# Conditioned residual stack: the slots of down's products, and the place of the down-weight split, in the last unit of each half

## Chip, core and metric

The kernel runs on one core of one Trainium2 chip. The metric is the time of one execution in microseconds (us). The engines are TensorE (PE, matrix products), VectorE (DVE), ScalarE (ACT), GpSimd (POOL) and SyncE (SP, which issues DMAs). Each engine works through its own queue of instructions in order, and semaphores tie the queues together.

## What is computed

The input x has 32 samples of 64 channels by 512 positions. Four layers are added to it one after another; each sample picks its weights by an index.

```python
x = x + einsum('bct,bcd->bdt', x, w0[idx_a]) + bias0[idx_a][:, :, None]     # layer 0
gate = x @ Wg + (x @ Ag[idx_a]) @ Bg[idx_a]                                  # layer 1
up   = x @ Wu + (x @ Au[idx_a]) @ Bu[idx_a]
h    = silu(gate) * up
x = x + h @ Wd + (h @ Ad[idx_a]) @ Bd[idx_a]
x = x + x @ W2.T + ((x @ A2[idx_b].T) @ B2[idx_b].T) * scal[idx_b]           # layer 2
x = x + einsum('bct,bcd->bdt', x, w3[idx_c])                                 # layer 3
```

FEAT is 512, the hidden width 2048, the rank of the adapters 16.

## The kernel before

Everything is float32. A product is made of three products of split values: each operand is split into a high part (a rounded copy, written by ACT) and a low part (the value less the high part, written by DVE), and PE multiplies high by high, high by low and low by high. So each tensor that PE reads needs an activation of ACT and then a subtraction of DVE.

Layer 1 runs in two halves of 1024 rows each (8 pairs of samples). A half has UNITS = 8 units, and a unit handles 256 hidden columns, so there are 16 units, 0 to 15; the last units of the halves are 7 and 15. A unit has a gate window and an up window. In each of them the four blocks of a 2 x 2 split product are made by seven partial products (a Strassen scheme): `p1`, `p6`, `p5`, then `c11_product`, `c21_product` and `c12_product`, with the adapter's product (`lora`) in between. DVE adds the partial results (`sum_u2` to `sum_c12`), and `gated` multiplies the up block by the silu of the gate block. There are four hidden blocks in a unit: `hs[f, t]`, with f the half of the hidden columns and t the half of the rows. `hs_high` (ACT) and `hs_low` (DVE) split them: (0, 0) and (1, 0) for the first half of the rows, (1, 1) and (0, 1) for the second. The block (1, 0) comes out of `sum_c21`.

The down projection of a unit is 8 tiles `down(unit, j)`: each of them six products of `hs` and the split weights `wds`, into one of two PSUM banks `psD`. Two tiles and one `ranks` (the adapter's products with `ads`, 4 of them) make one `downs(unit, at)`, at = 0 to 3; in the profile it is a row of 12 products on L1474 and one of 4 on L1483. DVE adds each tile to `X1` (`evict`, L1017). `down(unit, j)` waits for the eviction of tile j - 2, and `down(unit, 0)` also for the first split of `wds` and for `hs_low(unit, 1, 0)`.

The `downs` of a unit are done during the next unit, in four slots that `down_slots` gives: behind `c11_product` and `c21_product` of the gate window, and behind `c11_product` and `c21_product` of the up window. The `downs` of unit 7 and unit 15 have no such next unit: they come directly behind `c12_product`, those of unit 7 between the adapters' input products of the second half (L1353), those of unit 15 between transposes of layer 2's weights (`table`, L1583).

The split of the down weights is `wd_high` (ACT, L589, two activations of `RD` into `wds`) and `wd_low` (DVE, L960, two subtractions); that of the selected adapter weights is `ad_high` (L595) and `ad_low` (L965). `wd_high(unit)` waits for its load and for the last product of `down` of the unit before, since `wds` has one buffer. In units that have a next one in the same half they are done in the next gate window. In units 7 and 15 ACT does them at the end of the up window. At the turn between the halves (unit 7) the queues also hold splits and sums of x for the second half: `xc_high` and `xc_low` (L535, L882), `t1_sum` (L902), and GpSimd copies the selected adapter tables (`select_a`, L419), the first of which waits for `sum_c21`.

The order of each queue is written out by hand. The lines that `wd_high` and `wd_low` consist of:

```python
act.wait_ge(s_dld, 16 * (unit + 1))
if unit:
    act.wait_ge(s_down, HP * unit)
for f in range(2):
    nc.scalar.activation(wds[:, f, 0, :], RD[:, f, :], ACT.Copy).then_inc(s_wdh, 1)
```

```python
for f in range(2):
    dve.wait_ge(s_wdh, 2 * unit + f + 1)
    nc.vector.tensor_tensor(wds[:, f, 1, :], RD[:, f, :], wds[:, f, 0, :].bitcast(f32), ALU.subtract).then_inc(s_wdl, 1)
```

Of the kernel before, what the change touches and what calls it, by code (L numbers as in the profile page):

```python
# [5 lines left out]
def conditioned_residual_stack(nc, x, idx_a, bias0, idx_b, idx_c, w0, wg, wu, wd, ag, bg, au, bu, ad, bd,  # L6
# [20 lines left out]
    UNITS = FT // 2  # L27
# [16 lines left out]
    with ctx:  # L44
# [136 lines left out]
        def down_slots(unit):  # L181

            if unit % UNITS == 0:
                return [[], [], [], []]
            return [[], [0], [1, 2], [3]] if unit == 1 else [[0], [1], [2], [3]]


        s_idx = [sem(f"s_idx{n}") for n in range(3)]
# [38 lines left out]
        with nc.Block() as block:  # L227
# [271 lines left out]
            def _(act):  # L499
# [91 lines left out]
                def ad_high(unit):  # L591
                    act.wait_ge(s_adsel, unit + 1)
                    if unit:
                        act.wait_ge(s_rank, 4 * unit)
                    nc.scalar.activation(ads[:, :, :, 0, :], adsel[:, :, :, :], ACT.Copy).then_inc(s_adh, 1)  # L595
# [51 lines left out]
                def up_window(unit):  # L647
                    n, i = 2 * unit + 1, unit % UNITS
                    turn = unit == UNITS - 1
                    silu(unit, 2 * unit, 1, 3)  # L650
                    p1_copy(n)
                    if turn:
                        xc_high(1, B11)
                    b_high(2 * unit + 1, 1)
                    if unit + 1 < ALL and not turn:
                        g_high(unit + 1)
                    if unit == 0:
                        x1_bias(HP + 4)
                        xr_copy(HP + 3)
                        x1_bias(HP + 5)  # L660
                        xr_copy(HP + 4)
                    hs_high(unit, 0, 0, 1)
                    if turn:
                        xc_high(1, B21)
                        xc_high(1, T3)
                    hs_high(unit, 1, 0, 3)
                    if unit == 0:
                        x1_bias(HP + 6)
                        xr_copy(HP + 5)
                        x1_bias(HP + 7)  # L670
                    if unit + 1 < ALL and not turn:
                        b_high(2 * unit + 2, 0)
                    hs_high(unit, 1, 1, 2)
                    if unit == 0:
                        xr_copy(HP + 6)
                        xr_copy(HP + 7)
                    if turn:
                        xc_high(1, T2)
                    if i == UNITS - 1:
                        wd_high(unit)  # L680
                        ad_high(unit)


                act.wait_ge(s_nothing, 1)
# [109 lines left out]
            def _(dve):  # L794
# [272 lines left out]
                def up_window(unit):  # L1067
                    n, i = 2 * unit + 1, unit % UNITS
                    slots = down_slots(unit)
                    turn = unit == UNITS - 1  # L1070
                    sum_c12(n - 1, hid[:, 1, :])
                    if unit + 1 < ALL and not turn:
                        g_combine(unit + 1)
                    b_low(2 * unit + 1, 1)
                    sum_u2(n)
                    if unit + 1 < ALL and not turn:
                        w_low(G, unit + 1)
                    if turn:
                        xc_low(1, B11)
                        t2_sum(1)  # L1080
                    gated(unit, n, 0, 1, 0)
                    sum_u3(n)
                    sum_half22(n, tmp[:, 3, :], 1)
                    hs_low(unit, 0, 0, 1)
                    evicts(unit, slots[2], 0)
                    evicts(unit, slots[2], 1)
                    sum_c22(n, tmp[:, 3, :])
                    gated(unit, n, 3, 2, 2)
                    if turn:
                        xc_low(1, B21)  # L1090
                    sum_c21(n, tmp[:, 2, :])
                    gated(unit, n, 2, 3, 3)
                    evicts(unit, slots[3], 0)
                    hs_low(unit, 1, 0, 2)
                    evicts(unit, slots[3], 1)
                    if turn:
                        xc_low(1, T3)
                    if unit + 1 < ALL and not turn:
                        b_low(2 * unit + 2, 0)
                    hs_low(unit, 1, 1, 3)  # L1100
                    if unit == 2:
                        t3_sum(1)
                        layer3_zeros()
                        offsets(1, 2)
                    if turn:
                        t1_sum(1)
# [48 lines left out]
                for unit in range(ALL):  # L1155
                    gate_window(unit)
                    up_window(unit)
                    if unit == UNITS - 1:
                        n = 2 * unit + 1
                        wd_low(unit)  # L1160
                        sum_c12(n, tmp[:, 1, :])
                        gated(unit, n, 1, 4, 4)
                        ad_low(unit)
                        hs_low(unit, 0, 1, 4)
                        evict(unit, 0)
                        evict(unit, 1)
# [24 lines left out]
                        u_own(1, 3)  # L1191
                        ud_mask(0)
                        b_low(2 * unit + 2, 0)
                wd_low(ALL - 1)

                def table_low(n):
                    dve.wait_ge(s_th, n + 1)
# [56 lines left out]
                n, unit = LASTP, ALL - 1  # L1254
                sum_c12(n, tmp[:, 1, :])
                gated(unit, n, 1, 4, 4)
                ad_low(unit)
                hs_low(unit, 0, 1, 4)
                ud_low(0)
                evict(unit, 0)  # L1260
# [456 lines left out]
```

## Time and profile before

| | us |
|---|---|
| median of 3 runs | 766.35 |
| lowest and highest | 765.55, 767.71 |
| profiled execution | 767.69 |
| its span, first to last instruction | 765.9 |
| PE busy | 727.8 (95%) |
| DVE busy | 601.1 (78%) |
| ACT busy | 284.8 (37%) |
| POOL busy | 255.3 (33%) |

A unit in the middle of a half takes 17.94 us (from one of its sets of products to the same of the next), and PE has no idle time in it. A row of a timeline gives the start, the length, the engine, the line, the operation with its output and input, and how many instructions were merged into it; in brackets is the idle time of the engine ahead of it and what ended that. Where PE goes from one row to the next without a wait, the rows overlap by 0.1 to 0.2 us, since products are pipelined.

### The profile page before, as it was taken

The numbers are of one execution on the slowest core, as the hardware profiler recorded it, in microseconds if no ns is written. First come the engines' busy times: TensorE is split into PE (matmuls) and PEld (weight loads), VectorE is DVE, ScalarE is ACT, GpSimd is POOL, SyncE is SP. The second block draws the span as 40 slices with busy tenths as digits, with TensorE's granted clock in tenths as the row PEclk, the third lists the DMA queues.
The fourth block names the chain that finished last, engine by engine and source line by source line (L and its number), as shares of the span: only waits on it lengthen the run. The fifth ranks groups of instructions, "written<-read, shape, count | busy, mean of one in ns | idle before, by whom it ended". The sixth has DMA issues, their size and how long they took to land.

```text
span 765.9 us, 10652 instructions
## 1 busy us (share of the span) xinstructions
PE 727.8 (95%) x3626; PEld 606.9 (79%) x3626; DVE 601.1 (78%) x1010; ACT 284.8 (37%) x508; POOL 255.3 (33%) x489
## 2 busy tenths in 40 slices
PE   6779889999999999989899999999999999899997
PEld 4547678888888888878778888888888888788886
DVE  7975768797878778799898979787888877766675
ACT  3445523333424333434353334242434333134232
POOL 4724231515223232350327162534425231241100
PEclk9979999999999999999999999999999999999999
DMA  7366520313212121203723232221212061212112
GB/s 209 87 81 194 164 80 29 104 37 108 83 56 83 55 84 56 83 27 111 248 59 109 71 103 73 70 86 58 89 55 85 28 192 32 79 29 70 42 55 83
DMA packets 65941, 66.02 MB, mean 86 GB/s; under 512 B 31712, under 2 KB 48096, under 8 KB 65888
## 3 DMA queue, kind: packets, MB, share of 16 engines
q1 hardware_dynamic: 57248, 45.92, 19.9%
q0 software_dynamic: 7296, 19.41, 8.7%
q8 instruction: 29, 0.48, 0.2%
q10 hardware_dynamic: 1344, 0.02, 0.1%
q14 instruction: 24, 0.20, 0.1%
HBM read 56.94 MB, written 8.39 MB: 85 GB/s over the span
## 4 chain that ended last, share of the span: by engine, by line
PE 84%; DVE 10%; issue 2%; ACT 2%; DMA 1%; POOLq 0%; POOL 0%; ACTq 0%; DVEq 0%
PE bank L1376 36%; PE bank L1474 22%; PE bank L1384 7%; PE bank L1633 6%; PE bank L1483 4%; PE bank L1622 2%; PE bank L1326 1%; PE bank L1599 1%; PE bank L1639 1%; DVE XC L882 1%; PE bank L1650 1%; PE bank L1611 1%; DVE hid L1001 1%; PE bank L1353 1%; DVE hs L1007 1%
## 5 line engine op out<-in xcount | busy, mean ns | idle before, releaser
L1376 PE MATMUL bank<-XC,WC 128*128 128x512 f32 x1344 | 332.9, 394 | 6.7 <-DVE tmp L975 2.2
L1376 PEld LDWEIGHTS bank<-XC,WC 128*128 128x128 f32 x1344 | 245.5, 190 | 54.8 <-issue 4.7
L1474 PE MATMUL bank<-wds,hs 128*128 128x512 f32 x768 | 187.6, 394 | 6.6 <-DVE X L1017 3.3
L1474 PEld LDWEIGHTS bank<-wds,hs 128*128 128x128 f32 x768 | 142.9, 190 | 35.8 <-DVE wds L960 3.8
L398 POOL DMA_INDIRECT BR<-in_L_cond_Bu_dram,boffs x64 | 71.9, 1124 | 265.7 <-DVE BL L954 251.1
L398 POOL DMA_INDIRECT BR<-in_L_cond_Bg_dram,boffs x64 | 76.1, 1189 | 95.2 <-DVE BL L954 80.2
L620 ACT ACTIVATE hs<-hid 128x512 fp32r<-128x512 f32 x64 | 40.3, 630 | 164.4 <-DVE hid L1001 111.4
L1017 DVE TENSOR_TENSOR X<-bank,X 128x512 f32<-128x512 f32 x128 | 86.5, 686 | 17.5 <-PE bank L1474 15.3
L614 ACT ACTIVATE hid<-hid 128x512 f32<-128x512 f32 x48 | 30.4, 633 | 148.4 <-DVE hid L984 75.9
L1384 PEld LDWEIGHTS bank<-UT,BL 128*128 128x128 f32 x512 | 76.4, 190 | 10.0 <-issue 2.1
L1384 PE MATMUL bank<-UT,BL 128*128 128x256 f32 x512 | 81.9, 283 | 1.3 <-ACT hid L611 1.3
L954 DVE TENSOR_TENSOR BL<-BR,BL 128x512 fp32r<-128x512 f32 x64 | 44.2, 690 | 19.1 <-ACT BL L582 19.1
L1007 DVE TENSOR_TENSOR hs<-hid,hs 128x512 fp32r<-128x512 f32 x64 | 44.1, 689 | 8.7 <-ACT hs L620 7.1
L1633 PE MATMUL bank<-XC 128*128 128x512 f32 x192 | 46.9, 393 | 0.0
L432 POOL COPY adsel<-ad_raw 128x32 f32 x256 | 44.2, 221 | 0.1
L1483 PEld LDWEIGHTS bank<-hs,ads 128*128 128x128 f32 x256 | 39.0, 189 | 5.8 <-DVE ads L965 1.0
L1633 PEld LDWEIGHTS bank<-XC 128*128 128x128 f32 x192 | 35.5, 188 | 7.1
L1483 PE MATMUL bank<-hs,ads 128*128 128x256 f32 x256 | 40.9, 282 | 0.3 <-DVE ads L965 0.3
L582 ACT ACTIVATE BL<-BR 128x512 fp32r<-128x512 f32 x64 | 39.7, 620 | 1.0 <-DMA BR<-in_L_cond_Bu_dram,boffs 1.0
L932 DVE TENSOR_TENSOR WC<-SC,WC 128x1024 fp32r<-128x1024 f32 x32 | 39.0, 1220 | 0.0
L548 ACT ACTIVATE WC<-SC 128x1024 fp32r<-128x1024 f32 x32 | 33.6, 1049 | 11.2 <-DVE SC L919 11.2
L1001 DVE TENSOR_TENSOR hid<-tmp,hid 128x512 f32<-128x512 f32 x48 | 33.2, 692 | 5.0
(152 smaller groups left out, 827.9 us busy)
## 6 DMA issues: line engine op xcount, KB each, us to landing
RW<-in_L_cond_Wg_dram SPq DMA_DIRECT2D x16, 512.0 KB, 4.4
RW<-in_L_cond_Wu_dram SPq DMA_DIRECT2D x16, 512.0 KB, 5.1
RD<-in_L_cond_Wd_dram SPq DMA_DIRECT2D x16, 512.0 KB, 3.5
out_dram<-XR SPq DMA_DIRECT2D x16, 256.0 KB, 2.0
X<-in_x_dram SPq DMA_DIRECT2D x8, 256.0 KB, 6.2
udp<-in_x_dram SPq DMA_DIRECT2D x8, 256.0 KB, 4.5
x1park<-RD SPq DMA_DIRECT2D x8, 256.0 KB, 4.2
x2park<-X SPq DMA_DIRECT2D x8, 256.0 KB, 2.5
```

The source lines that it names most:

```text
L398: nc.gpsimd.indirect_dma_start(BR[:, q, :], None, rows, bass.IndirectOffsetOnAxis(boffs[:, at:at + 1].bitcast(u32), 0), element_offset=i * ...
L432: last = nc.gpsimd.tensor_copy(adsel[:, :, n // DS, n % DS * RANK:(n % DS + 1) * RANK], ad_raw[:, 2 * i:2 * i + 2, bass.ds(col, RANK)])
L620: nc.scalar.activation(hs[:, f, 0, t * 512:(t + 1) * 512], hid[:, 2 * f + t, :], ACT.Copy).then_inc(s_hh, 1)
L954: nc.vector.tensor_tensor(BL[:, 1, at, :], BR[:, at, :], BL[:, 0, at, :].bitcast(f32), ALU.subtract).then_inc(s_bl, 1)
L1001: nc.vector.tensor_tensor(hid[:, block_, :], tmp[:, {3: 3, 2: 2, 1: 1}[block_], :], hid[:, block_, :], ALU.mult).then_inc(s_hid, 1)
L1007: nc.vector.tensor_tensor(hs[:, f, 1, at], hid[:, 2 * f + t, :], hs[:, f, 0, at].bitcast(f32), ALU.subtract).then_inc(s_hl, 1)
L1017: nc.vector.tensor_tensor(X1[:, j, :], psD[j % 2][:, :], X1[:, j, :], ALU.add).then_inc(s_evict, 1)
L1376: last = nc.tensor.matmul(psum[:, :], WC[:, t, left, a, k, :], XC[:, right, b, k, :], start=(first and k == 0 and n == 0), stop=(k == 1 an ...
L1384: last = nc.tensor.matmul(psum[:, q * QT:(q + 1) * QT], BL[:, a, 2 * tok + q, f * P:(f + 1) * P], UT[:, j, (2 * tok + q) * QT:(2 * tok + q ...
L1474: last = nc.tensor.matmul(psD[j % 2][:, :], hs[:, f, a, j * P:(j + 1) * P], wds[:, f, b, :], start=(f == 0 and n == 0), stop=(f == 1 and n ...
L1483: last = nc.tensor.matmul(psR[q // 2][:, q % 2 * QT:(q % 2 + 1) * QT], ads[:, f, q, :, :].rearrange("p a m -> p (a m)"), hs[:, f, b, q * Q ...
L1633: nc.tensor.matmul(psD[q][:, :], x2t[d % 2][:, a, k, q * P:(q + 1) * P], W2T[:, b, k, :], start=(k == 0 and n == 0), stop=False)
```

## The change

Three things change, all in units 7 and 15 alone.

1. `down_slots` puts the quads 2 and 3 of the unit before both into the third slot (behind `c11_product` of the up window) and leaves the fourth empty. PE and the evictions on DVE both go by it.
2. On ACT `wd_high(unit)` and `ad_high(unit)` move from the end of the up window to the place between `hs_high(unit, 1, 0)` and `hs_high(unit, 1, 1)`.
3. On DVE `wd_low(unit)` and `ad_low(unit)` move from behind the up window (`wd_low` ahead of `sum_c12`, `ad_low` behind the last `gated`) to the place directly behind `gated` order 3, ahead of `hs_low(unit, 1, 0)`.

```diff
--- before.py
+++ after.py
@@ -182,7 +182,10 @@
 
             if unit % UNITS == 0:
                 return [[], [], [], []]
-            return [[], [0], [1, 2], [3]] if unit == 1 else [[0], [1], [2], [3]]
+            if unit == 1:
+                return [[], [0], [1, 2], [3]]
+
+            return [[0], [1], [2, 3], []] if unit % UNITS == UNITS - 1 else [[0], [1], [2], [3]]
 
 
         s_idx = [sem(f"s_idx{n}") for n in range(3)]
@@ -670,15 +673,15 @@
                         x1_bias(HP + 7)
                     if unit + 1 < ALL and not turn:
                         b_high(2 * unit + 2, 0)
+                    if i == UNITS - 1:
+                        wd_high(unit)
+                        ad_high(unit)
                     hs_high(unit, 1, 1, 2)
                     if unit == 0:
                         xr_copy(HP + 6)
                         xr_copy(HP + 7)
                     if turn:
                         xc_high(1, T2)
-                    if i == UNITS - 1:
-                        wd_high(unit)
-                        ad_high(unit)
 
 
                 act.wait_ge(s_nothing, 1)
@@ -1090,6 +1093,9 @@
                         xc_low(1, B21)
                     sum_c21(n, tmp[:, 2, :])
                     gated(unit, n, 2, 3, 3)
+                    if unit % UNITS == UNITS - 1:
+                        wd_low(unit)
+                        ad_low(unit)
                     evicts(unit, slots[3], 0)
                     hs_low(unit, 1, 0, 2)
                     evicts(unit, slots[3], 1)
@@ -1157,10 +1163,8 @@
                     up_window(unit)
                     if unit == UNITS - 1:
                         n = 2 * unit + 1
-                        wd_low(unit)
                         sum_c12(n, tmp[:, 1, :])
                         gated(unit, n, 1, 4, 4)
-                        ad_low(unit)
                         hs_low(unit, 0, 1, 4)
                         evict(unit, 0)
                         evict(unit, 1)
@@ -1191,7 +1195,6 @@
                         u_own(1, 3)
                         ud_mask(0)
                         b_low(2 * unit + 2, 0)
-                wd_low(ALL - 1)
 
                 def table_low(n):
                     dve.wait_ge(s_th, n + 1)
@@ -1254,7 +1257,6 @@
                 n, unit = LASTP, ALL - 1
                 sum_c12(n, tmp[:, 1, :])
                 gated(unit, n, 1, 4, 4)
-                ad_low(unit)
                 hs_low(unit, 0, 1, 4)
                 ud_low(0)
                 evict(unit, 0)
```

PE, end of unit 7. Before, from the first `c11_product` rows of the up window to the first `downs` of unit 7:

```order
L1376 MATMUL bank<-XC,WC 128x512 x6
L1474 MATMUL bank<-wds,hs 128x512 x12
L1483 MATMUL bank<-hs,ads 128x256 x4
L1384 MATMUL bank<-UT,BL 128x256 x4
L1376 MATMUL bank<-XC,WC 128x512 x6
L1384 MATMUL bank<-UT,BL 128x256 x4
L1474 MATMUL bank<-wds,hs 128x512 x12
L1483 MATMUL bank<-hs,ads 128x256 x4
L1376 MATMUL bank<-XC,WC 128x512 x6
L1384 MATMUL bank<-UT,BL 128x256 x4
L1474 MATMUL bank<-wds,hs 128x512 x12
```

Now:

```order
L1378 MATMUL bank<-XC,WC 128x512 x6
L1476 MATMUL bank<-wds,hs 128x512 x12
L1485 MATMUL bank<-hs,ads 128x256 x4
L1476 MATMUL bank<-wds,hs 128x512 x12
L1485 MATMUL bank<-hs,ads 128x256 x4
L1386 MATMUL bank<-UT,BL 128x256 x4
L1378 MATMUL bank<-XC,WC 128x512 x6
L1386 MATMUL bank<-UT,BL 128x256 x4
L1378 MATMUL bank<-XC,WC 128x512 x6
L1386 MATMUL bank<-UT,BL 128x256 x4
L1476 MATMUL bank<-wds,hs 128x512 x12
```

The second set of 12 and 4 (`downs(6, 3)`) has moved ahead of `c21_product` (L1384, L1376, L1384 in the first, L1386, L1378, L1386 in the second).

DVE, end of unit 7, from `sum_c21` on (L988 before, L991 now). L1017/L1020 is an eviction, L1007/L1010 `hs_low`, L1001/L1004 `gated`, L882/L885 `xc_low`, L902/L905 `t1_sum`. Before:

```order
L988 TENSOR_TENSOR tmp<-bank,tmp 128x512
L1001 TENSOR_TENSOR hid<-tmp,hid 128x512
L1017 TENSOR_TENSOR X<-bank,X 128x512
L1007 TENSOR_TENSOR hs<-hid,hs 128x512
L1017 TENSOR_TENSOR X<-bank,X 128x512
L882 TENSOR_TENSOR XC<-XR,XC 128x1024
L1007 TENSOR_TENSOR hs<-hid,hs 128x512
L902 TENSOR_TENSOR XR<-XR 128x2x512
L960 TENSOR_TENSOR wds<-RD,wds 128x512 x2
L992 TENSOR_TENSOR tmp<-bank,tmp 128x512
L1001 TENSOR_TENSOR hid<-tmp,hid 128x512
L965 TENSOR_TENSOR ads<-adsel,ads 128x8x64
```

Now:

```order
L991 TENSOR_TENSOR tmp<-bank,tmp 128x512
L1004 TENSOR_TENSOR hid<-tmp,hid 128x512
L963 TENSOR_TENSOR wds<-RD,wds 128x512 x2
L968 TENSOR_TENSOR ads<-adsel,ads 128x8x64
L1010 TENSOR_TENSOR hs<-hid,hs 128x512
L885 TENSOR_TENSOR XC<-XR,XC 128x1024
L1010 TENSOR_TENSOR hs<-hid,hs 128x512
L905 TENSOR_TENSOR XR<-XR 128x2x512
L995 TENSOR_TENSOR tmp<-bank,tmp 128x512
L1004 TENSOR_TENSOR hid<-tmp,hid 128x512
L1010 TENSOR_TENSOR hs<-hid,hs 128x512
```

The splits of `wds` and `ads` stand ahead of `hs_low` of block (1, 0) where they stood behind `t1_sum` and behind the last `gated`; both evictions in this piece have moved to an earlier place.

ACT, end of unit 7, from `hs_high` of block (0, 0) on. Before:

```order
L620 ACTIVATE hs<-hid 128x512
L535 ACTIVATE XC<-XR 128x1024 x2
L620 ACTIVATE hs<-hid 128x512 x2
L535 ACTIVATE XC<-XR 128x1024
L589 ACTIVATE wds<-RD 128x512 x2
L595 ACTIVATE ads<-adsel 128x8x64
L620 ACTIVATE hs<-hid 128x512
```

Now:

```order
L623 ACTIVATE hs<-hid 128x512
L538 ACTIVATE XC<-XR 128x1024 x2
L623 ACTIVATE hs<-hid 128x512
L592 ACTIVATE wds<-RD 128x512 x2
L598 ACTIVATE ads<-adsel 128x8x64
L623 ACTIVATE hs<-hid 128x512
L538 ACTIVATE XC<-XR 128x1024
L623 ACTIVATE hs<-hid 128x512
```

The splits have moved up by two places, and both stay behind `hs_high` of block (1, 0), the second L620 before and the second L623 now.

## Rows read from the trace of the kernel before

**Rows 1.** The page: the span, and the chain that ended last, by engine.

```profile
span 765.9 us, 10652 instructions
...
PE 84%; DVE 10%; issue 2%; ACT 2%; DMA 1%; POOLq 0%; POOL 0%; ACTq 0%; DVEq 0%
```

**Rows 2.** The waits of PE over the whole span: us in total, times, longest.

```profile
PE bank L1474 <- DVE X L1017: 3.3, 2, 2.2
PE bank L1474 <- DVE wds L960: 3.3, 2, 3.0
```

**Rows 3.** Timeline of PE, end of unit 7: start us, us, engine, line, what.

```profile
335.65 2.91 PE L1474 MATMUL bank<-wds,hs 128*128 128x512 f32 x12
...
338.87 1.55 PE L1376 MATMUL bank<-XC,WC 128*128 128x512 f32 x6
...
343.89 4.60 PE L1474 MATMUL bank<-wds,hs 128*128 128x512 f32 x12 [3.00 <-DVE wds L960]
...
348.80 2.89 PE L1474 MATMUL bank<-wds,hs 128*128 128x512 f32 x12
```

**Rows 4.** Timeline of DVE over the same stretch.

```profile
332.67 1.28 DVE L1017 TENSOR_TENSOR X<-bank,X 128x512 f32<-128x512 f32 x2
334.06 0.69 DVE L984 TENSOR_TENSOR tmp<-bank,tmp 128x512 f32<-128x512 f32 x1
...
337.39 0.69 DVE L1001 TENSOR_TENSOR hid<-tmp,hid 128x512 f32<-128x512 f32 x1
...
340.01 1.21 DVE L882 TENSOR_TENSOR XC<-XR,XC 128x1024 fp32r<-128x1024 f32 x1
...
341.84 1.30 DVE L902 TENSOR_TENSOR XR<-XR 128x1024 f32<-128x1024 f32 x1
343.07 1.47 DVE L960 TENSOR_TENSOR wds<-RD,wds 128x512 fp32r<-128x512 f32 x2
...
345.24 0.69 DVE L1001 TENSOR_TENSOR hid<-tmp,hid 128x512 f32<-128x512 f32 x1
...
347.23 0.68 DVE L1017 TENSOR_TENSOR X<-bank,X 128x512 f32<-128x512 f32 x1
```

**Rows 5.** Timeline of ACT over the same stretch.

```profile
338.12 0.63 ACT L620 ACTIVATE hs<-hid 128x512 fp32r<-128x512 f32 x1 [4.72 <-DVE hid L1001]
...
340.62 1.13 ACT L589 ACTIVATE wds<-RD 128x512 fp32r<-128x512 f32 x2
341.66 0.61 ACT L595 ACTIVATE ads<-adsel 128x512 fp32r<-128x512 f32 x1
```

**Rows 6.** Windows of half a microsecond, PE: busy, then the granted clock (PEclk).

```profile
344.40:344.90 0.50, 0.50 (x3) 0.54 0.00 0
...
347.40:347.90 0.50, 0.50 (x3) 0.55 0.00 0
```

**Rows 7.** Timeline of PE, end of unit 15 and start of the tail.

```profile
645.94 3.01 PE L1474 MATMUL bank<-wds,hs 128*128 128x512 f32 x12 [0.26 <-DVE wds L960]
...
649.26 1.04 PE L1583 MATMUL bank<-ident,RW 128*128 128x128 f32 x8
651.41 3.02 PE L1474 MATMUL bank<-wds,hs 128*128 128x512 f32 x12 [1.11 <-DVE X L1017]
```

**Rows 8.** Timeline of DVE over that stretch.

```profile
641.44 0.69 DVE L1001 TENSOR_TENSOR hid<-tmp,hid 128x512 f32<-128x512 f32 x1
...
648.58 0.69 DVE L1007 TENSOR_TENSOR hs<-hid,hs 128x512 fp32r<-128x512 f32 x1
...
650.67 1.28 DVE L1017 TENSOR_TENSOR X<-bank,X 128x512 f32<-128x512 f32 x2
```

**Rows 9.** Splits (L960) and copies (L419): ns min/median/max; then GpSimd's timeline, unit 7.

```profile
L960 DVE TENSOR_TENSOR wds<-RD,wds x32: 680/684/772, 87.6 to 645.8; 128x512 fp32r<-128x512 f32 x32
...
L419 POOL COPY tmp<-RW x32: 279/289/1313, 15.6 to 347.7; 128x128 f32 x32
...
337.57 7.11 POOL L419 COPY tmp<-RW 128x128 f32 x12 [5.28 <-DVE tmp L988]
```

## The prediction

> **What bounds the kernel now.** I read the page first: 84% of the chain that ended last is TensorE (PE) and 10% VectorE (DVE) [rows 1]. So a change counts only where PE idles, or comes to idle. The waits of PE [rows 2] name the two idle times that this change is about: `down`'s products waiting for the split weights (`wds`, 3.00 us at unit 7 and 0.26 us at unit 15), and `down`'s products waiting for an eviction of `psD` (X; one of the two is 1.11 us, the other 2.2 us and early in the program). Then the timelines of PE, DVE and ACT around the end of unit 7 [rows 3 to 5] and of unit 15 [rows 7, 8]. At unit 7 PE stands still until 343.89, and its next twelve products take 4.60 us, where twelve that also start from a standstill take 3.02 us at 651.41: 1.58 us more. The granted clock reads 0.54 and 0.55 at both ends of that stretch [rows 6], the 1.2 GHz level. So this one wait costs 3.00 + 1.58 = 4.6 us, and the `wds` split is what ends it. Who is last there is the question: `down(unit, 0)` waits for the split weights and also for `hs_low(unit, 1, 0)`, the low part of the hidden block that `gated` order 3 makes out of `sum_c21`. Before, that `hs_low` was long done, and the split stood six instructions of DVE behind that `gated`'s own, as the rows of order above show.
>
> **The part on PE: `downs(unit - 1, 3)` goes ahead of `c21_product`.** Nothing is added: the set of 12 + 4 products takes 338.87 - 335.65 = 3.22 us [rows 3], and PE reaches the end of `c12_product` at the same moment as before (about 340.9, and 645.7 at unit 15). But `c21_product` ends 3.22 us later, and what comes out of it is later by as much. Before, 3.22 us of `downs` and then `c12_product` stood between the end of `c21_product` and `down(unit, 0)`; now only `c12_product` does. Evictions do not hold the moved set up: the first of them runs at 332.67 and is done at about 333.4 [rows 4], when the set would start. At unit 7 the row of DVE instructions from `sum_c22` (334.06) to the end of the third `gated` (337.39 + 0.69 = 338.08) [rows 4] has no eviction in it before or after, so it shifts as it stands: 338.08 + 3.22 = 341.30. At unit 15 the same `gated` ends at 641.44 + 0.69 = 642.13 [rows 8], and now at 645.35.
>
> **The part on ACT and DVE: the splits move up, but only to a place behind that `gated`.** On ACT `wd_high` now stands behind `hs_high(unit, 1, 0)`, which waits for it. After `gated` ends: 0.04 us, then `hs_high`; the next one of this size begins 0.54 us after; the first `wds` activation lasts 0.61, from the 1.13 for two and 0.61 for `ads` [rows 5]. That is 1.19 us. On DVE the queue is now `wd_low` (two), `ad_low`, `hs_low(unit, 1, 0)`. Two instructions of 512 elements back to back take 1.28 us where one takes 0.69, so 0.60 from start to start [rows 4]. The first `wd_low` starts 1.21 after the `gated`, `hs_low` 3 x 0.60 = 1.80 later, and ends after 0.69; with 0.04 to PE it is 3.74 us. So `down(unit, 0)` starts at 341.30 + 3.74 = 345.04 at unit 7 (before: 343.89) and at 645.35 + 3.74 = 649.09 at unit 15 (before: 645.94) [rows 3, 7]. The stall does not go; it changes its releaser from the split to `hs_low`, because the split and `ads` now stand ahead of `hs_low` in DVE's queue, and because `hs_low`'s input is late. PE idles some 4.1 us and 3.4 us, where it idled 3.00 and 0.26.
>
> **What is late next, unit 7.** `down(7, 2)` needs the eviction of block 0, which DVE gives only after the rest of its row. From the start of `hs_low(7, 1, 0)` at 344.31: 0.60 to `xc_low` of T3, 1.13 to `hs_low(7, 1, 1)`, 0.70 to `t1_sum`, 1.23 to `sum_c12` (before, the split stood there, from 341.84 to 343.07), 0.79 to `gated` (343.07 to 345.24 less 1.38 for the split), so `gated` starts at 348.76; the eviction of block 0 starts 1.99 behind it as before (345.24 to 347.23) [rows 4], at 350.75, and is done at 351.43. Before it was done at 347.91, 0.9 us before PE asked for it. So PE begins the next twelve products at 351.46, and from a standstill they take 3.02: end 354.48. Before: 348.80 + 2.89 = 351.69 [rows 3]. That is 2.8 us. The slow clock hides in it: 345.04 + 4.60 and 0.47 for `ranks` (3.22 less 2.75) is 350.1. I add 0.3 for GpSimd's copies of the adapter tables, which run beside DVE there: the two splits of unit 7 take 1.47 us together beside them, the longest split of all (772 ns) against a median of 684 [rows 4, 9], so 0.09 for each of four instructions up to the start of `down`. The bounds are 0 and 0.5 (six instructions). Unit 7: 3.1 us.
>
> A rule of the Trainium skill would make more of those copies (SBUF — State Buffer, "Who interferes with whom"): a DVE instruction with two SBUF inputs and a GpSimd instruction that reads SBUF exclude each other, and the second blocks until the first is done. By it the later splits can each wait for a whole copy; the rows show 0.09 us each, and the delay is on GpSimd's side, whose copies range from 279 to 1313 ns [rows 9]. By the rule read at its worst the time is that of the fourth rival, by the rows it is my sum.
>
> **What is late next, unit 15.** There is no `xc_low` and no `t1_sum`. `hs_low(15, 1, 0)` starts at 648.36, `hs_low(15, 1, 1)` 648.96, `sum_c12` 649.56, `gated` 650.35 to 651.04, `hs_high` 0.67 with its start, `hs_low(15, 0, 1)` 651.73. The eviction stood 650.67 - 648.58 = 2.09 behind that one [rows 8], so 653.82, done 654.50. PE itself: from 645.94 to the end of the first eight table transposes, 649.26 + 1.04 = 650.30, are 4.36 us [rows 7]; from 649.09 that gives 653.45 at full clock, and 655.03 with the slow stretch of unit 7 (1.58). I take the slow stretch, since the idle time is longer (3.4 us) than the one that had it (3.00). Then nothing waits, and twelve products that follow others without a wait add 2.75 (2.89 less the 0.14 by which such rows overlap), so they end at 657.8, against 654.43 before [rows 7]: 3.4 us. At full clock the eviction decides: 654.54 + 3.02 is 3.1 us later. Were all twelve products slow (5.5 us instead of 4.60), it is 4.3.
>
> **The rest.** Behind both places the chain is PE and DVE alone, so the delays add up and stay. DMA queues: SP's next weight loads wait for the same `wd_low`, which is later or earlier by 3 us at most, and are needed some 20 us later. GpSimd's table copies start 3.2 us later (they wait for `sum_c21`) and are needed at 350 for `a_sum`, which itself moves on. These cost nothing. If that cover were gone, the table copies would cost up to their 3.2 us less the 2.8 by which everything else is late, 0.4 us.
>
> **Sum.** 3.1 + 3.4 = 6.5 us. The profiled execution: span 765.9 [rows 1], 772.4 after; with what lies around it 767.69, 774.2 after. Against the median of the runs, 766.35: **772.8 us**. Bounds of the terms: 2.8 + 3.1 = 5.9 to 3.3 + 4.3 = 7.6.
>
> **Rivals.**
> 1. *It does what it says, and the time falls.* The split is done under `c12_product`, and `down(unit, 0)` finds all ready. Then 3.00 + 1.58 at unit 7 and 0.26 at unit 15 go: 4.8 us, 761.5. It decides by one thing: whether `hs_low(unit, 1, 0)` ends before 340.9 (645.7). For it: the split was last in the trace. Against it: the input of that `hs_low` is there at 341.30 (645.35) alone. 0.03.
> 2. *Only the last unit counts.* The second half is entered over x, table and weight work of DVE, and PE's delay there is taken up by waits: then 3.4 alone, 769.8. For it: 10% of the chain is DVE's [rows 1], so that a delay of PE alone could be taken up. Against it: DVE is late by as much, since its evictions wait for the delayed products. 0.08.
> 3. *No change.* Both stalls hide, or the gain at one place pays the loss at the other: 766.4. It would need unit 7's wait to vanish while unit 15 loses 3 to 4 us. 0.04.
> 4. *Whole copies in the way of DVE.* Seven two-input instructions of unit 7 each stand behind a copy of about 0.6 us (7.11 us for twelve in that stretch, 0.59 each [rows 9]): 4.3 in place of 0.3, 776.8. 0.04.
>
> **Chances.** My forecast has 0.81. The range is the terms' bounds widened by the spread of single runs (765.55 to 767.71, up to 1.4 from the median), 770.9 to 775.4, and reaches down toward the second rival: 770.2 to 775.4. A measurement of this kernel tells about 0.3%, 2.3 us, from no change. Faster 0.03 (rival 1), within it 0.04 (rival 3), slower 0.93 (forecast, rivals 2 and 4).
>
> **What would show it.** In the new profile: PE's row for `down` of units 7 and 15 with an idle time of 4 and 3.4 us, released by `hs_low`, not by the split; `wd_high` starting just after `hs_high(unit, 1, 0)`; a granted clock near 0.5 after both; a second idle time at unit 7 of about 1 us that an eviction ends; everything up to unit 7's third slot unchanged. It is wrong if `down(7, 0)` starts before 343.9, if the clock stays up after either stall (0.3 less), or if the delay of 3 us behind unit 7 is gone by unit 9.

## The result, and the profile after

| | before | after |
|---|---|---|
| median, us | 766.50 (765.55 to 767.71, 4 runs) | 774.51 (774.23 to 775.80, 4 runs) |
| ratio, 95% interval | | 1.0107 (1.0088 to 1.0126) |
| profiled execution, us | 767.69 | 774.75 |
| its span, us | 765.9 | 772.9 |

The change costs 8.0 us; 6.5 were forecast. Since the time up to unit 7 differs by 1 to 2 us from one execution to the next (320.7 to 322.8 us in the traces here), spans mislead by as much. I cut each trace at three rows of PE that every kernel here has: the row of 24 products (`p1`, `p6`, `p5` and the first six of `c11`) of the up window in units 7, 8 and 15. **Turn** is from unit 7's row to unit 8's, **tail** is from unit 15's row to the end of the span. What lies between is 246.8 us in every trace.

| | up to unit 7's row | turn | between | tail |
|---|---|---|---|---|
| before | 322.79 | 58.00 | 246.80 | 138.31 |
| after | 321.66 | 61.86 | 246.80 | 142.58 |

So the turn costs 3.9 us and the tail 4.3, 8.1 together, beside the 8.0 between the medians; the span's own 7.0 are these less the 1.1 by which this execution started sooner.

The page of after, and the waits of PE:

```profile
span 772.9 us, 10652 instructions
...
PE 84%; DVE 11%; issue 2%; ACT 2%; DMA 1%; SPq 0%; ACTq 0%; DVEq 0%
```

```profile
PE bank L1476 <- issue: 8.0, 2, 4.5
...
PE bank L1476 <- DVE X L1020: 3.1, 2, 2.2
```

In place of the waits for `wds` of 3.00 and 0.26 us and of the 1.11 us for an eviction [rows 2] stand 8.0 us in two waits that the profile puts down to no releaser ("issue"), and 0.9 us for an eviction (3.1 less the early 2.2). PE, end of unit 7:

```profile
335.61 0.64 PE L1386 MATMUL bank<-UT,BL 128*128 128x256 f32 x4
...
337.95 1.55 PE L1378 MATMUL bank<-XC,WC 128*128 128x512 f32 x6
...
344.47 5.46 PE L1476 MATMUL bank<-wds,hs 128*128 128x512 f32 x12 [4.50 <-issue]
...
351.42 3.00 PE L1476 MATMUL bank<-wds,hs 128*128 128x512 f32 x12 [0.89 <-DVE X L1020]
```

This answers to [rows 3]. The products of `downs(7, 0)` start 22.81 us behind unit 7's row of 24 (344.47 - 321.66), before 21.10 (343.89 - 322.79). They take 5.46 us instead of 4.60, and the next set waits 0.89 us more. DVE in the same place:

```profile
336.36 0.69 DVE L987 TENSOR_TENSOR tmp<-bank,tmp 128x512 f32<-128x512 f32 x1 [0.33 <-PE bank L1386]
...
339.69 0.69 DVE L1004 TENSOR_TENSOR hid<-tmp,hid 128x512 f32<-128x512 f32 x1
341.60 1.39 DVE L963 TENSOR_TENSOR wds<-RD,wds 128x512 fp32r<-128x512 f32 x2 [1.22 <-ACT wds L592]
342.91 0.77 DVE L968 TENSOR_TENSOR ads<-adsel,ads 128x512 fp32r<-128x512 f32 x1
343.60 0.77 DVE L1010 TENSOR_TENSOR hs<-hid,hs 128x512 fp32r<-128x512 f32 x1
...
346.22 1.30 DVE L905 TENSOR_TENSOR XR<-XR 128x1024 f32<-128x1024 f32 x1
347.45 0.68 DVE L995 TENSOR_TENSOR tmp<-bank,tmp 128x512 f32<-128x512 f32 x1
348.58 0.69 DVE L1004 TENSOR_TENSOR hid<-tmp,hid 128x512 f32<-128x512 f32 x1 [0.46 <-DVE tmp L995]
...
350.69 1.27 DVE L1020 TENSOR_TENSOR X<-bank,X 128x512 f32<-128x512 f32 x2
```

This answers to [rows 4]. Behind the third `gated` (339.69) DVE idles 1.22 us for ScalarE's split, then come the splits of `wds` and `ads`, and `hs_low` of block (1, 0) at 343.60. It ends at 344.37, and PE starts 0.10 later: the "issue" wait is the wait for `hs_low`. ScalarE:

```profile
340.42 0.63 ACT L623 ACTIVATE hs<-hid 128x512 fp32r<-128x512 f32 x1 [8.15 <-DVE hid L1004]
340.95 1.13 ACT L592 ACTIVATE wds<-RD 128x512 fp32r<-128x512 f32 x2
```

The split follows `hs_high` by 0.53 us. The granted clock (last but two of the columns) while the twelve products ran:

```profile
345.00:345.50 0.50, 0.50 (x3) 0.50 0.00 0
...
349.50:350.00 0.50, 0.50 (x4) 0.50 0.00 0
350.00:350.50 0.50, 0.50 (x4) 0.89 0.00 0
```

Half speed for the whole set, against 3.5 us of it before [rows 6]. Unit 15, PE and then DVE:

```profile
651.91 5.46 PE L1476 MATMUL bank<-wds,hs 128*128 128x512 f32 x12 [3.48 <-issue]
...
657.71 1.04 PE L1585 MATMUL bank<-ident,RW 128*128 128x128 f32 x8
658.50 3.01 PE L1476 MATMUL bank<-wds,hs 128*128 128x512 f32 x12
```

```profile
651.12 1.29 DVE L1010 TENSOR_TENSOR hs<-hid,hs 128x512 fp32r<-128x512 f32 x2
...
656.59 1.50 DVE L1020 TENSOR_TENSOR X<-bank,X 128x512 f32<-128x512 f32 x2
```

These answer to [rows 7, 8]. The eviction of block 0 is done at about 657.28, and PE comes to `downs(15, 1)` only at 658.50, held by its own slow set and not by the eviction.

### The profile page after: what moved, and what is told of

It is laid out like the page before. It is cut to its first block, busy times and chain, and to the rows that moved or that the text cites. A ratio compares the mean times of both kernels' runs of the same rounds, so it can differ in the third digit from the quotient of the medians.

```text
span 772.9 us, 10652 instructions
## 1 busy us (share of the span) xinstructions
PE 731.1 (95%) x3626; PEld 610.4 (79%) x3626; DVE 601.5 (78%) x1010; ACT 284.7 (37%) x508; POOL 257.4 (33%) x489
## 4 chain that ended last, share of the span: by engine, by line
PE 84%; DVE 11%; issue 2%; ACT 2%; DMA 1%; SPq 0%; ACTq 0%; DVEq 0%
PE bank L1378 36%; PE bank L1476 22%; PE bank L1386 7%; PE bank L1635 6%; PE bank L1485 4%; PE bank L1624 2%; PE bank L1601 1%; PE bank L1328 1%; PE bank L1641 1%; DVE XC L885 1%; PE bank L1652 1%; PE bank L1613 1%; DVE hid L1004 1%; PE bank L1355 1%; DVE hs L1010 1%
## 5 line engine op out<-in xcount | busy, mean ns | idle before, releaser
L1378 PE MATMUL bank<-XC,WC 128*128 128x512 f32 x1344 | 332.6, 394 | 6.4 <-DVE tmp L978 2.2
L1378 PEld LDWEIGHTS bank<-XC,WC 128*128 128x128 f32 x1344 | 245.4, 190 | 54.3 <-issue 4.0
L1476 PE MATMUL bank<-wds,hs 128*128 128x512 f32 x768 | 191.0, 399 | 11.1 <-issue 8.0
L1476 PEld LDWEIGHTS bank<-wds,hs 128*128 128x128 f32 x768 | 145.0, 192 | 41.1 <-issue 8.3
L401 POOL DMA_INDIRECT BR<-in_L_cond_Bu_dram,boffs x64 | 73.8, 1154 | 262.6 <-DVE BL L957 248.0
L623 ACT ACTIVATE hs<-hid 128x512 fp32r<-128x512 f32 x64 | 40.3, 629 | 172.4 <-DVE hid L1004 120.9
L1020 DVE TENSOR_TENSOR X<-bank,X 128x512 f32<-128x512 f32 x128 | 86.5, 686 | 20.6 <-PE bank L1476 18.3
L1386 PEld LDWEIGHTS bank<-UT,BL 128*128 128x128 f32 x512 | 76.4, 190 | 9.9 <-issue 2.0
L1386 PE MATMUL bank<-UT,BL 128*128 128x256 f32 x512 | 81.9, 282 | 1.3 <-ACT hid L614 1.3
L1010 DVE TENSOR_TENSOR hs<-hid,hs 128x512 fp32r<-128x512 f32 x64 | 44.2, 692 | 9.2 <-ACT hs L623 8.1
L435 POOL COPY adsel<-ad_raw 128x32 f32 x256 | 46.0, 228 | 0.1
L1004 DVE TENSOR_TENSOR hid<-tmp,hid 128x512 f32<-128x512 f32 x48 | 33.2, 693 | 5.3 <-DVE tmp L995 0.5
```

The costliest lines, as they stand in the source:

```text
L401: nc.gpsimd.indirect_dma_start(BR[:, q, :], None, rows, bass.IndirectOffsetOnAxis(boffs[:, at:at + 1].bitcast(u32), 0), element_offset=i * ...
L435: last = nc.gpsimd.tensor_copy(adsel[:, :, n // DS, n % DS * RANK:(n % DS + 1) * RANK], ad_raw[:, 2 * i:2 * i + 2, bass.ds(col, RANK)])
L623: nc.scalar.activation(hs[:, f, 0, t * 512:(t + 1) * 512], hid[:, 2 * f + t, :], ACT.Copy).then_inc(s_hh, 1)
L1004: nc.vector.tensor_tensor(hid[:, block_, :], tmp[:, {3: 3, 2: 2, 1: 1}[block_], :], hid[:, block_, :], ALU.mult).then_inc(s_hid, 1)
L1010: nc.vector.tensor_tensor(hs[:, f, 1, at], hid[:, 2 * f + t, :], hs[:, f, 0, at].bitcast(f32), ALU.subtract).then_inc(s_hl, 1)
L1020: nc.vector.tensor_tensor(X1[:, j, :], psD[j % 2][:, :], X1[:, j, :], ALU.add).then_inc(s_evict, 1)
```

## The experiments

All changes are in units 7 and 15. Times are medians, with the ratio to the kernel before, which was measured beside each group of four rows; turn and tail are from the one trace of each run.

| run | median | ratio (95%) | turn | tail |
|---|---|---|---|---|
| slots alone | 773.01 | 1.0080 (1.0055 to 1.0105) | 62.19 | 140.59 |
| split alone | 772.08 | 1.0068 (1.0044 to 1.0093) | 61.91 | 140.17 |
| ScalarE's split first | 773.41 | 1.0086 (1.0057 to 1.0115) | 62.27 | 140.38 |
| `hs_low` first | 776.52 | 1.0127 (1.0090 to 1.0164) | 64.11 | 140.92 |
| after, zeros in first waits | 776.33 | 1.0123 (1.0105 to 1.0141) | 64.60 | 141.47 |
| before, zeros at unit 7 | 766.07 | 0.9984 (0.9975 to 0.9993) | 57.30 | 138.31 |
| before, eviction first in tail | 765.21 | 0.9976 (0.9966 to 0.9986) | 58.03 | 136.90 |
| early eviction, both ends | 763.82 | 0.9954 (0.9937 to 0.9970) | 56.35 | 136.37 |
| after, zeros in all waits | 774.31 | 1.0092 (1.0069 to 1.0114) | 61.91 | 141.46 |
| ScalarE's split first, zeros | 772.04 | 1.0076 (1.0051 to 1.0100) | 60.68 | 140.11 |
| few copies | 773.69 | 1.0084 (1.0060 to 1.0107) | 61.20 | 141.55 |
| x work late | 774.96 | 1.0108 (1.0086 to 1.0129) | 60.96 | 141.67 |

### The two halves of the change, one at a time

Slots alone:

```diff
+            return [[0], [1], [2, 3], []] if unit % UNITS == UNITS - 1 else [[0], [1], [2], [3]]
```

> The kernel before with the moved slots alone; the split of the down weights stays where it was. Theory Q (what ends the wait of down's products is hs_low of block (1, 0), late because its input comes 3.2 us later): the third gated ends 3.2 us later than before at units 7 and 15, the first products of down start about 2.5 us later at unit 7 and 2.0 us later at unit 15, in all some +5.4 us on 766.5, 771.9. Theory S (only the new place of the split costs, since it stands behind hs_high on ScalarE): no change, 766.5.

```profile
345.97 5.49 PE L1477 MATMUL bank<-wds,hs 128*128 128x512 f32 x12 [5.71 <-DVE wds L963]
...
651.32 4.60 PE L1477 MATMUL bank<-wds,hs 128*128 128x512 f32 x12 [2.31 <-DVE wds L963]
```

```profile
341.37 0.70 DVE L1010 TENSOR_TENSOR hs<-hid,hs 128x512 fp32r<-128x512 f32 x1 [0.70 <-ACT hs L623]
...
345.14 1.46 DVE L963 TENSOR_TENSOR wds<-RD,wds 128x512 fp32r<-128x512 f32 x2
```

The times of theory Q hold: unit 7's set starts 24.05 us behind its row of 24 (345.97 - 321.92), 2.95 later than before, and unit 15's 20.41 (651.32 - 630.91), 2.06 later. Theory S falls. The releaser that theory Q names does not hold here: `hs_low` of (1, 0) ends at 342.07, 3.9 us before PE starts, and PE still waits for the split, as in before. What the slots make late is all that DVE does behind the third `gated` (3.46 us later at unit 7), and the split stands in that row. The sum is 6.5 us in the two stretches against 5.4 expected. At unit 7 the slow set took 5.49 us instead of 4.60, which with its `ranks` is 1.2 us that nothing hides; and the clock fell at unit 15 too, where PE had idled 2.31 us.

Split alone (the slots of before put back into the changed kernel):

> The changed kernel with the slots of before: the split alone is moved. Theory Q: ScalarE's first split waits for the last product of the moved set and starts at about the time of before less 2 us, VectorE waits for it with hs_low of (1, 0) and an eviction queued behind; unit 7's down starts 1.4 us earlier and at full clock, but the eviction of its block 0 is late, +1.5 us there; unit 15 +1.7 us; 769.7. Theory S: nearly the whole 8.0 us of the change, 774.5. If the slots alone cost (a third view): 766.5 or less.

```profile
341.24 3.00 PE L1473 MATMUL bank<-wds,hs 128*128 128x512 f32 x12 [1.99 <-DVE hs L1007]
...
348.50 5.44 PE L1473 MATMUL bank<-wds,hs 128*128 128x512 f32 x12 [3.79 <-DVE X L1017]
```

The start of `down` is 1.0 us earlier (20.09 against 21.10, where 1.4 was expected) and at full clock. But the next set then waits 3.79 us for an eviction; in that wait the granted clock falls (0.50 from 347.0 on), and the set takes 5.44 us. Expected +3.2 us, measured +5.8 in the two stretches: 3.9 instead of 1.5 at unit 7, 1.9 instead of 1.7 at unit 15. So each half alone costs 5.8 to 6.5 us, both together 8.1. At unit 15 the halves add up (2.28 and 1.86, together 4.27). At unit 7 they do not (4.19 and 3.91, together 3.86): each alone has a slow set behind which PE waits for nothing, while in after PE still waits 0.89 us behind the slow set.

### Which queue makes it late

ScalarE's split ahead of `hs_high` of (1, 0):

```diff
+                    if i == UNITS - 1:
+                        wd_high(unit)
+                        ad_high(unit)
                     hs_high(unit, 1, 0, 3)
-                    if i == UNITS - 1:
-                        wd_high(unit)
-                        ad_high(unit)
                     hs_high(unit, 1, 1, 2)
```

> The changed kernel with the splits of ScalarE ahead of hs_high of block (1, 0) instead of behind it; VectorE's queue as in the change. Theory Q: VectorE's 1.22 us of waiting for the split go, down starts 1.2 us earlier at both places; at unit 15 the idle time falls to 2.3 us, and if the granted clock then stays at full speed the eviction of block 0 is the bound there, 2.4 us less in all; unit 7 gives 1.2 us; 774.5 - 3.6 = 770.9. Rival (the lateness of the hidden block alone bounds, the split costs nothing): 774.5.

```profile
342.95 4.58 PE L1476 MATMUL bank<-wds,hs 128*128 128x512 f32 x12 [3.29 <-issue]
...
349.89 4.60 PE L1476 MATMUL bank<-wds,hs 128*128 128x512 f32 x12 [1.89 <-DVE X L1020]
```

Its granted clock:

```profile
344.50:345.50 1.00, 1.00 (x3) 0.50 0.00 0
...
347.50:348.50 1.00, 0.50 (x5) 1.00 0.03 8
...
351.50:352.50 1.00, 1.00 (x4) 0.50 0.73 138
```

The first set starts 21.59 us behind the row of 24, 1.22 earlier than in after, to the hundredth what DVE had idled. Yet the turn is 0.4 us longer. The clock came back, and fell again behind the second wait of 1.89 us, on a set that nothing hides (4.60 us). At unit 15 the idle time was 2.18 us, and the clock fell all the same; I had expected it to stay up. The tail is 2.2 us shorter than in after even so: 1.3 by the earlier start, the rest by a slow set of 4.58 us instead of 5.46.

VectorE's `hs_low` of (1, 0) ahead of its splits:

```diff
+                    evicts(unit, slots[3], 0)
+                    hs_low(unit, 1, 0, 2)
                     if unit % UNITS == UNITS - 1:
                         wd_low(unit)
                         ad_low(unit)
-                    evicts(unit, slots[3], 0)
-                    hs_low(unit, 1, 0, 2)
```

> The changed kernel with VectorE's hs_low of block (1, 0) ahead of the splits of wds and ads. Theory Q: down starts about 1.7 us earlier at both places, now released by the split; the eviction of block 0 comes 0.6 to 0.85 us earlier, and the granted clock stays up at unit 15: 774.5 - 2.6 = 771.9. Theory S: no change, 774.5, since the split was last anyway.

```profile
343.35 4.62 PE L1476 MATMUL bank<-wds,hs 128*128 128x512 f32 x12 [2.56 <-DVE wds L963]
...
351.73 5.49 PE L1476 MATMUL bank<-wds,hs 128*128 128x512 f32 x12 [3.29 <-DVE X L1020]
```

`down` starts 1.95 us earlier than in after (20.86 behind the row, expected 1.7) and is now released by the split: of the split and `hs_low`, the one that stands last in the queue of DVE ends this wait. The time gets no better: the tail is 1.7 us shorter, the turn 2.3 longer. There the next set starts 0.5 us earlier only (29.24 against 29.76), as PE waits 3.29 us for the eviction of block 0, and it runs slow in full, 5.49 us. Theory Q was right on the start and wrong on the time.

### The clock by itself

Products of zeros into an unused bank keep PE at work while it waits:

```diff
+                keep_warm(26)
                 downs(UNITS - 1, 0)
+                keep_warm(22)
                 downs(UNITS - 1, 1)
...
+                keep_warm(26)
                 downs(ALL - 1, 0)
```

The run with zeros in the first waits lacks the middle one.

> The changed kernel with 26 products of zeros (some 3 us of TensorE work into an unused bank) in front of down's products of units 7 and 15, so that TensorE is not idle while it waits. Theory K (the slow stretch is what made unit 15 cost 4.3 us instead of 3.1): the granted clock stays at full speed, down's twelve products take about 3.0 us instead of 5.46 at both places; unit 15 gains 1.2 us and is then bound by the eviction of block 0; unit 7 gains nothing, since the eviction of its block 0 was last anyway: 773.3. If the slow clock costs its full 2.5 us at each place: 769.5. If it costs nothing: 774.5.

```profile
343.53 2.99 PE L1476 MATMUL bank<-wds,hs 128*128 128x512 f32 x12 [1.39 <-issue]
...
350.48 5.49 PE L1476 MATMUL bank<-wds,hs 128*128 128x512 f32 x12 [3.49 <-DVE X L1020]
```

> The changed kernel with products of zeros in both waits of unit 7 (26 in front of its first down products, 22 in front of the third tile's) and 26 at unit 15. In the trace of the run with 26 alone, the stretch from the last row of 24 products of unit 7 to that of unit 8 grew to 64.6 us, 2.7 more than in the change. Theory K (those 2.7 us are the slow clock, which fell again in the second wait, on products that nothing hides): the stretch is 61.9 us again, and the stretch from unit 15's row to the end 141.5: 773.4. Theory V (VectorE or the banks are disturbed by the zeros): the stretch stays at 64 us, 776.

```profile
345.03 3.00 PE L1476 MATMUL bank<-wds,hs 128*128 128x512 f32 x12 [1.39 <-issue]
...
351.98 3.04 PE L1476 MATMUL bank<-wds,hs 128*128 128x512 f32 x12 [0.83 <-DVE X L1020]
...
652.53 2.98 PE L1476 MATMUL bank<-wds,hs 128*128 128x512 f32 x12 [0.37 <-issue]
...
657.96 3.01 PE L1476 MATMUL bank<-wds,hs 128*128 128x512 f32 x12 [1.10 <-DVE X L1020]
```

At unit 15 theory K holds: 2.98 instead of 5.46 us, a tail of 141.47 and 141.46 instead of 142.58, and the eviction is then the bound (1.10 us of waiting). But the slow set does not cost that much in each execution. The runs with few copies and with the x work late, further down, leave unit 15 as it is in after; PE idles the same 3.48 us, and the set takes 4.42 and 4.58 us. This is the second:

```profile
651.91 4.58 PE L1474 MATMUL bank<-wds,hs 128*128 128x512 f32 x12 [3.48 <-issue]
```

Their tails, 141.55 and 141.67, are within 0.2 us of those with zeros.

At unit 7 the first run shows how the clock moves on: the first set is fast, PE then waits 3.49 us for the eviction, and the set behind it takes 5.49 us; the turn is 2.7 us longer. With zeros in that wait as well it is 61.91, that of after, and theory V falls. So in after the slow clock costs nothing at unit 7, since it falls on a set behind which PE would wait anyway, and 0.1 to 1.1 us at unit 15, 1.1 in the trace of after.

The same for the kernel before, unit 7 only, 22 products:

> The kernel before with 22 products of zeros in front of down's products of unit 7. If TensorE bounds the turn between the halves: twelve products in 3.0 instead of 4.60 us, 1.0 to 1.6 us less, 765.2. If VectorE bounds the turn (it has under 1.3 us of idle time from 343 to 377 us): 0 to 0.3 us less, 766.4.

```profile
341.88 3.04 PE L1474 MATMUL bank<-wds,hs 128*128 128x512 f32 x12 [0.36 <-DVE wds L960]
...
345.97 3.01 PE L1474 MATMUL bank<-wds,hs 128*128 128x512 f32 x12 [0.57 <-DVE X L1017]
```

The set takes 3.04 us instead of 4.60, then PE waits 0.57 for the eviction; the turn gains 0.7 us, between the two expectations. So PE and DVE are nearly level there.

ScalarE's split first, with zeros (16, 22 and 16):

> The run with ScalarE's splits ahead of hs_high of (1, 0), with products of zeros in the waits (16, 22 and 16). Without them that run gained nothing at unit 7 (62.3 us for the stretch), although down started 1.2 us earlier. Theory K (the slow clock took what the earlier start gave): 60.6 us for unit 7's stretch, 140.3 for the tail, in all 771.0. Rival (the eviction of block 0 does not come earlier in effect, something else bounds): 62.3 us, 773.4.

Turn 60.68 and tail 140.11, 1.2 and 1.35 us less than the same with ScalarE's split behind. Theory K holds to 0.2 us in each stretch: the earlier start was real, and the clock had eaten it.

### GpSimd's copies, and what stands ahead of the eviction

One of four copies in each part is left at the turn; the second half then works with incomplete adapter tables, so this run is good for its times alone.

```diff
-                    for s in range(DS):
+                    for s in range(DS - 1 if h else 0, DS):
```

> The changed kernel with one of four of GpSimd's table copies in each part at the turn (the adapter tables of the second half are incomplete, so twelve copies are left out). Theory P (copies beside VectorE lengthen its instructions by 0.09 us each): the splits, hs_low and t1_sum of unit 7 take 0.69, 0.69 and 1.22 us again where they took 0.77 and 1.30, down starts 0.3 us earlier, unit 7's stretch is 61.3 to 61.5 us instead of 61.86. By an exclusive lock for whole copies: a gain of over 1 us.

DVE, to be held against that of after:

```profile
343.58 0.69 DVE L968 TENSOR_TENSOR ads<-adsel,ads 128x512 fp32r<-128x512 f32 x1
344.18 0.69 DVE L1010 TENSOR_TENSOR hs<-hid,hs 128x512 fp32r<-128x512 f32 x1
...
346.52 1.22 DVE L905 TENSOR_TENSOR XR<-XR 128x1024 f32<-128x1024 f32 x1
347.65 0.69 DVE L995 TENSOR_TENSOR tmp<-bank,tmp 128x512 f32<-128x512 f32 x1
348.80 0.69 DVE L1004 TENSOR_TENSOR hid<-tmp,hid 128x512 f32<-128x512 f32 x1 [0.46 <-DVE tmp L995]
```

0.69 and 1.22 us as expected, and the turn is 61.20: 0.66 us less. Between the third `gated` and the eviction eight instructions of DVE ran longer beside the copies, all with both inputs in SBUF: the two splits of `wds` by 0.10 us together, the other six by 0.08 to 0.11 us each. The forecast had counted four of them, six at most. The gain stays under 1 us, against the exclusive lock for whole copies.

The last run moves two instructions of DVE from the up window to a place behind the evictions:

```diff
                         evict(unit, 1)
+                        xc_low(1, T3)
+                        t1_sum(1)
                         a_low(1, 0)
```

> The changed kernel with VectorE's xc_low of T3 and t1_sum of the turn behind the evictions of blocks 0 and 1 of unit 7. If the eviction of block 0 is what ends TensorE's second wait there, that wait (0.89 us) goes, since the eviction comes 2.4 us earlier; then the slow products and the adapter split (a_low) are next: unit 7's stretch 61.0 to 61.5 us instead of 61.86. If the eviction bound all along and nothing else is near: 59.5. If it did not bound: 61.86.

```profile
345.38 4.54 PE L1474 MATMUL bank<-wds,hs 128*128 128x512 f32 x12 [4.50 <-issue]
...
350.23 2.91 PE L1474 MATMUL bank<-wds,hs 128*128 128x512 f32 x12
...
354.37 3.14 PE L1353 MATMUL bank<-XC,BL 128*128 128x256 f32 x24 [0.75 <-DVE BL L951]
```

The second wait is gone and the turn is 60.96: the eviction of block 0 was what ended that wait, and 0.9 us is all that it was worth, since the adapter split (`a_low`) is next. Part of the 0.9 may be the slow set, 4.54 us here and 5.46 in after. The median of the four executions, 774.96, shows no gain; the traced one, 773.85, is the fastest of them.

### Versions faster than both

In the tail of the kernel before, the evictions of blocks 0 and 1 go ahead of `ud_low`:

```diff
-                ud_low(0)
                 evict(unit, 0)
                 evict(unit, 1)
+                ud_low(0)
```

> The kernel before with VectorE's evictions of blocks 0 and 1 of unit 15 ahead of the low part of the adapter block (ud_low). TensorE's 1.11 us of waiting for the eviction goes: 765.4. If something else is last there by the same time: 766.5.

The tail is 1.41 us shorter, a little more than the wait. And for both ends, with the slots of before and ScalarE's splits where the change puts them (in the tail the order is `evict` of block 0, `hs_low`, `evict` of block 1, `ud_low`):

```diff
                     evicts(unit, slots[3], 1)
-                    if turn:
-                        xc_low(1, T3)
+                    if unit % UNITS == UNITS - 1:
+                        wd_low(unit)
+                        ad_low(unit)
...
-                        wd_low(unit)
                         sum_c12(n, tmp[:, 1, :])
                         gated(unit, n, 1, 4, 4)
-                        ad_low(unit)
-                        hs_low(unit, 0, 1, 4)
                         evict(unit, 0)
+                        hs_low(unit, 0, 1, 4)
                         evict(unit, 1)
+                        xc_low(1, T3)
+                        t1_sum(1)
```

> The slots of before. ScalarE splits the down weights right behind hs_high of (1, 0); VectorE does hs_low of (1, 0) and the last eviction of the unit before first, then the splits, then hs_low (1, 1), sum_c12, gated, the eviction of block 0, and only then the x work of the second half. Expected: TensorE's wait of 3.00 us at unit 7 falls under 1 us with the clock at full speed, but VectorE bounds the turn, so 0.9 to 1.2 us less there; unit 15 loses its waits of 0.26 and 1.11 us: 764.2. If VectorE does not bound the turn: up to 4.6 us less at unit 7, 760.5.

```profile
343.10 3.14 PE L1471 MATMUL bank<-wds,hs 128*128 128x512 f32 x12 [0.57 <-DVE X L1017]
...
348.26 3.15 PE L1350 MATMUL bank<-XC,BL 128*128 128x256 f32 x24 [1.55 <-DVE BL L948]
```

The wait for the split is gone and the clock stays up, but two waits for DVE stand in its place: 0.57 us for the eviction and 1.55 us for `a_low`. The turn is 1.65 us shorter, the tail 1.94, the median 3.6 us under that of before. VectorE bounds the turn: 4.6 us of wait and slow clock went, 2.1 us came back as these two waits, and the gain is 1.65.

## Why the prediction was right, and where it was not

- **The split's wait goes, `hs_low`'s takes its place: right.** `hs_low` ends 0.10 us before PE starts at both places. The start lay 22.81 us behind unit 7's row of 24, and 345.04 + 0.3 was 22.55; at unit 15 it is 21.59, and 649.09 was 21.50.
- **`c21` and what follows is 3.22 us later: right, with 0.2 us more at unit 7.** Two sets back to back took 3.29 and 3.33 us instead of 3.22. The second starts at 332.28, behind an eviction that ends at 332.23, so evictions did hold them a little; the text had said that they don't.
- **The second wait at unit 7: the mechanism was right, its size was short.** The next set was due at 28.97 behind the row (351.46 + 0.3) and came at 29.76, and the turn cost 3.9 us instead of 3.1. The term for the copies was mis-sized: 0.3 with a bound of 0.5, measured 0.66 for three quarters of the copies. Besides, `gated` began 1.13 us behind `sum_c12` and not 0.79 (347.45 and 348.58), which no row of before showed.
- **The slow stretch at unit 15 was mis-sized.** It was taken from before (12 products in 4.60 us) and came to 5.46. The bound "all twelve slow" (5.5 us, 4.3 later) is what happened in the trace of after: 4.27. The two other traces with the same unit 15 have sets of 4.42 and 4.58 us and tails 3.2 and 3.4 us over that of before, which is the forecast; the miss lies in which of the two lengths the slow set takes, and no row of before could tell that. That the eviction would cost 3.1 at full clock is confirmed by the run with zeros, 141.46 - 138.31 = 3.15.
- **The slow clock hides at unit 7: right** (61.86 with it and 61.91 without).
- **Rivals.** The first (the wait goes, 4.8 us less) fails on `hs_low` as forecast; with the slots of before and another order on both engines the wait does go, but for 3.6 us in all. The second fails: the turn's 3.9 us stay (246.80 us behind it in both traces). The third (no change) is outside the interval of the ratio, 1.0088 to 1.0126. The fourth's price of 4.3 us (seven times 0.59 is 4.1) is excluded: with a quarter of the copies the turn gains 0.66. The rule beside it, from the Trainium skill (SBUF — State Buffer, "Who interferes with whom"), is borne out in kind, since the instructions of DVE with two SBUF inputs are the ones that get longer, but by 0.1 us each. Some do not even show that: in before `xc_low` at 340.01 takes 1.21 us beside the copies [rows 4, 9], the 1.22 of the same instruction at 335.47, ahead of them.

The sum of 6.5 us fell short of 8.1 by 0.8 at unit 7 and 0.9 at unit 15. The terms' own bounds ended at 7.6, so they did not hold it; the range did, by the width given to the spread of single runs. That the result lies inside is to that extent luck.

## What to carry to other kernels

Before moving a step ahead in a queue, write down for its new neighbours when their inputs are there: here a split that could be early stood behind an instruction whose input was late, and an instruction that PE waited for stood behind the split. When one wait of PE is shortened, look for the next one on the same path, since it takes over both the time and the slow clock. What helps is to put first, on the engine that is level with PE, what PE asks for next (the eviction), and the work of the next stage behind it.

## What the runs showed of the hardware

- In the turn and the tail the clock fell to the 1.2 GHz level with each idle time of PE of 3.00 us or more (3.00 to 5.71 us), and the sets of 12 products behind them took 4.36 to 5.49 us instead of 3.0. Between 2 and 3 us it fell at some places and not at others: 2.56, 2.31 and 2.18 us with a slow set, 2.28 us without (3.02 us, the `hs_low` first run). Every trace has a wait of 2.20 us for an eviction between 111 and 115 us: in twelve of them the set behind it took 2.96 to 3.01 us, in two (slots alone, and ScalarE's split first with zeros) 4.32 and 4.37 us, with a granted clock of 0.50. After 2.11 to 2.20 us near 31 us a row of 24 products took 3.13 and 3.14 us in two traces and 4.29 to 4.63 in the other twelve. After 1.89 us it fell once, where PE had been slow just before.
- The price of one fall differs by 1 us between executions: 5.46, 4.42 and 4.58 us at unit 15 after the same 3.48 us. In the first the granted clock is 0.50 from 650.5 on, 1.4 us before the set starts; in the last from 652.5 on, 0.6 us behind its start.
- `gated` behind `sum_c12` began 1.13 to 1.15 us after it in all eight traces of unit 7 where `t1_sum` stood directly ahead of `sum_c12` (after, for one), and 0.78 or 0.79 where another instruction stood between (before, slots alone, x work late). Fewer copies did not change it (347.65 to 348.80), and `xc_low`, of the same size, directly ahead of `sum_c21` does not do it (0.79, 338.90 to 339.69 in after). The cause was not tried.
